# First layer of a two-layer convolution block: crossed additions in place of copies between partition halves

### Which function is being tuned?

```python
# layer 0: displaced by whole pixels, then a separable 3x3 kernel for each group of 8 channels
x = x + _L0_conv_ref(_gn(x), L0_conv_offset)
# layer 1: 7x7, 5x3, 3x5 and two separable depthwise convolutions and a bias
x = x + _L1_conv_ref(_gn(x), w77, b77, w53, b53, w35, b35, w7w, w7h, w5w, w5h)
```

### What was edited?

The first layer's second pair is no longer copied to the other half: TensorE reads it in place, so its result lands in PSUM on the opposite partition half. VectorE takes the duo back with three additions in place of one: one of 128 partitions for the first pair, and two of 64 partitions, of which each reads one half of PSUM and writes the other half of x. The tile `HS0`, its copies and TensorE's wait for them are gone.

```diff
-        HS0 = sb("HS0", [P, NQ, 2, PIX], f16)
...
-            def swap0(u, group, qs):
-                sp.wait_ge(lo0_ready, u * NQ + qs.stop)
-                sp.dma_start(HS0[upper, qs, :, :], HL0[lower, qs, :, 1, :]).then_inc(swapped0[group], 16)
-                sp.dma_start(HS0[lower, qs, :, :], HL0[upper, qs, :, 1, :]).then_inc(swapped0[group], 16)
-
...
-                if a == 2:
-                    if live(s + 1):
-                        swap0(s + 1, 0, slice(0, 2))
...
-                if a == 0:
-                    if live(s):
-                        swap0(s, 1, slice(2, 3))
...
-                dve.scalar_tensor_tensor(xduo(u, q), ps_l0[:, :, :].rearrange("p s n -> p (s n)"),
-                                         1.0 / (ACT_SCALE * L0_SCALE), xduo(u, q), ALU.mult, ALU.add)\
-                    .then_inc(x1_ready, 1)
+                v = xduo(u, q)
+                for to, rows, s in ((slice(0, P), slice(0, P), 0), (lower, upper, 1), (upper, lower, 1)):
+                    cols = slice(s * PIX, (s + 1) * PIX)
+                    ins = dve.scalar_tensor_tensor(v[to, cols], ps_l0[rows, s, :], 1.0 / (ACT_SCALE * L0_SCALE),
+                                                   v[to, cols], ALU.mult, ALU.add)
+                ins.then_inc(x1_ready, 1)
...
-                pe.wait_ge(swapped0[q // 2], 32 * (u + 1))
...
-                h, l = ((HL0[:, q, n, 0, :], HS0[:, q, n, :]) for n in range(2))
+                h, l = ((HL0[:, q, n, 0, :], HL0[:, q, n, 1, :]) for n in range(2))
```

More of the change, by code:

```diff
@@ L142, in conv_block_kernel @@
         hankel_loaded = [sem(f"hankel_loaded{n}") for n in range(2)]
-        swapped0 = [sem(f"swapped0_{n}") for n in range(2)]
         swapped1 = [[sem(f"swapped1_{n}{m}") for m in range(2)] for n in range(2)]
```

### Where does the old version spend its time?

One profiled execution on the slowest core, in us unless ns is written; L12 is line 12 of the kernel. 1 busy time (PEld: TensorE's weight loads), 2 busy tenths in 40 slices (PEclk: granted clock), 3 DMA queues, 4 the chain that ended last, 5 costly groups with the idle time before them and its releaser, 6 DMA issues.

```text
span 3547.4 us, 111383 instructions
## 1 busy us (share of the span) xinstructions
PE 2806.3 (79%) x47878; PEld 1696.0 (48%) x47878; DVE 2334.2 (66%) x5012; ACT 2048.2 (58%) x2951; POOL 1628.2 (46%) x777
## 2 busy tenths in 40 slices
PE   1677887887887878787788877887877888778888
PEld 0344454444554445454445444454544444445555
DVE  5666676666676666766666666666666666666774
ACT  2555655665655556665566555656655665556563
POOL 2444544444544444454445444544444444445443
PEclk9899999999999999999999999999999999999999
DMA  6798898999998888998989888999899888899985
GB/s 125 150 201 187 184 202 196 194 200 197 195 205 186 193 185 195 207 197 189 200 196 195 184 190 191 195 199 202 194 194 195 192 191 187 183 197 195 203 193 130
DMA packets 1918908, 673.35 MB, mean 190 GB/s; under 512 B 1696626, under 2 KB 1893458, under 8 KB 1918418
## 3 DMA queue, kind: packets, MB, share of 16 engines
q1 hardware_dynamic: 1918418, 666.22, 86.9%
HBM read 262.39 MB, written 202.33 MB: 131 GB/s over the span
## 4 chain that ended last, share of the span: by engine, by line
PE 29%; SPq 22%; DVE 18%; DMA 15%; ACT 6%; POOL 6%; issue 4%; DVEq 0%; POOLq 0%; ACTq 0%
DMA HS<-HL 14%; PE ps_l_a L681 10%; PE ps_l_b L681 10%; DVE BN L539 9%; SPq L207 8%; PE ps_l L681 7%; ACT N L374 5%; SPq L216 4%; SPq L228 4%; POOL HL L341 4%; DVE X L621 3%; POOL HL L336 2%; SPq L222 2%; DVE X L609 2%; ACT HL L408 1%
## 5 line engine op out<-in xcount | busy, mean ns | idle before, releaser
L374 ACT ACTIVATE N<-X,COEF 128x384 f32<-128x384 f32 x2048 | 1253.2, 694 | 347.7 <-POOL HL L336 200.0
L341 POOL TENSOR_TENSOR HL<-N,HL 128x1024 f16<-128x1024 f32 x384 | 815.7, 2139 | 1362.7 <-ACT HL L408 1362.7
L681 PE MATMUL ps_l_a<-HL,WT 64*64 64x488 f16 (+3 forms) x8064 | 972.3, 397 | 250.0 <-DMA HS<-HL 249.2
L681 PE MATMUL ps_l_b<-HL,WT 64*64 64x488 f16 (+3 forms) x8064 | 964.2, 394 | 224.4 <-DMA HS<-HL 223.7
L336 POOL TENSOR_TENSOR HL<-N,HL 128x1024 f16<-128x1024 f16 x384 | 816.9, 2134 | 535.0 <-ACT HL L393 508.5
L681 PE MATMUL ps_l_a<-HS,WT 64*64 64x488 f16 (+3 forms) x8064 | 969.6, 397 | 0.0
L539 DVE BATCH_NORM_STATS2 BN<-X 128x6 f32<-128x384 f32 x2048 | 964.7, 544 | 0.1
L681 PE MATMUL ps_l_b<-HS,WT 64*64 64x488 f16 (+3 forms) x8064 | 962.0, 395 | 0.0
L681 PE MATMUL ps_l<-HL,MY 64*64 64x504 f16 (+1 forms) x6912 | 826.1, 380 | 40.2 <-DVE X L609 21.2
L681 PEld LDWEIGHTS ps_l_a<-HL,WT 64*64 64x64 f16 x8064 | 557.3, 113 | 620.6 <-issue 354.4
L681 PEld LDWEIGHTS ps_l_b<-HL,WT 64*64 64x64 f16 x8064 | 556.4, 113 | 592.9 <-issue 332.0
(11 more groups left out here) (84 smaller groups left out, 773.0 us busy)
## 6 DMA issues: line engine op xcount, KB each, us to landing
X<-in_x_dram SPq DMA_DIRECT2D x768, 256.0 KB, 4.8
out_dram<-X SPq DMA_DIRECT2D x768, 256.0 KB, 4.3
HS<-HL SPq DMA_DIRECT2D x512, 256.0 KB, 5.4
HS<-HL SPq DMA_DIRECT2D x512, 128.0 KB, 3.8
HK<-hankel_scratch SPq DMA_DIRECT2D x192, 261.0 KB, 5.4
HM<-shift_scratch SPq DMA_DIRECT2D x64, 144.0 KB, 4.3
hankel_scratch<-N SPq DMA_DIRECT2D x1, 830.2 KB, 4.2
shift_scratch<-MHL SPq DMA_DIRECT2D x1, 144.0 KB, 7.9
```

Source lines behind the costliest of these rows:

```text
L341: pool.tensor_tensor(l, N1[:, q * DUO:(q + 1) * DUO], h, ALU.subtract).then_inc(lo1_ready, 1)
L374: ins = act.activation(dst[:, :, i, :], src[:, :, i, :], IDENT, scale=COEF[:, s % 2, 0, n:n + 1], bias=COEF[:, s % 2, 1, n:n + 1])
L681: ins = pe.matmul(o[:, :, x0:x1], weight(s, j)[rows, :], v[:, :, x0 + j - reach:x1 + j - reach], start=(t == 0), stop=(done is not None an ...
```

### How long did it take before?

| what | before |
|---|---|
| time, median of 3 runs (lowest to highest) | 3551.16 us (3546.42 to 3553.47) |
| the profiled execution: time, span | 3549.22 us, 3547.4 us |
| TensorE (PE) matmuls busy | 2806.3 us, 79% |
| VectorE (DVE) busy | 2334.2 us, 66% |
| ScalarE (ACT) busy | 2048.2 us, 58% |
| GpSimd (POOL) busy | 1628.2 us, 46% |
| the DMA queue's packets | 666.22 MB, 86.9% of 16 engines' span |
| copies between halves, both layers (HS<-HL) | 512 of 256 KB and 512 of 128 KB |
| loads of x, stores of the result | 768 and 768 of 256 KB |

### Did it help?

New time over old: 0.9647, so faster.

The changed kernel takes 3425.03 us (median of 4 runs, 3412.2 to 3425.87), the kernel before beside it 3552.31 us: a ratio of 0.9647 (95% interval 0.961 to 0.9684), about 127 us less. The forecast was 251 us less.

A forecast was written before the change was run, and what follows sets the result against it. The prediction took the kernel to be held by a ring of work, not one engine at its peak, with TensorE's 2806 us as floor. It summed 3551 - 370 + 123 to about 3300 us, range 3140 to 3480 us.

The forecast's parts named there:

- TensorE's busy time, which the forecast held for unchanged: TensorE's work over the whole run was to stay the same, its 2806 us of busy time remaining the floor.
- Copies that are hardly waited for matter through the others' waits: First layer's copies, waited for 18.6 us, delay the second layer's copies in the shared queue, whose waits are 249.2 and 223.7 us.
- the 15% by bytes: First layer's copies were put at 100.7 of 666.2 MB, 15% of the queue's traffic.
- Three quarters of the 492 us of waits for copies go, about 370 us: TensorE's waits for copies between partition halves, 492 us, were estimated to shrink by three quarters, about 370 us.
- land faster: Second layer's copies, 5.23 us to land in the unit shown, would land faster once the first layer's copies left the queue.
- Three additions of 512 columns for one of 1024 cost 0.96 us more: On VectorE, 1223 ns becomes three times 729 ns, 2187 ns, also with 64 partitions and crossed halves; 370 us over 384 additions.
- the additions were hidden: Most added VectorE time would hide, as TensorE needs the result only after six microseconds of second-layer matmuls.
- One addition per unit on the path, 123 us: One addition in each of 128 units stands ahead of the statistics opening the ring's next round: about 123 us more.
- The way to a slower end: Second layer's copies wait as before, two additions per unit land in the ring: 3700 us; chance of slower 0.10.

### Why the forecast had the direction right and the size wrong

The main cause of the measured outcome: without the first layer's copies the DMA queue carries 100.7 MB less and TensorE stands less for the second layer's copies. With the old single addition kept, in a kernel that leaves out the crossing, that alone took 263 us off (3278 us). The longer crossed additions then cost about 138 us of it, as TensorE waits longer for the matmul that sums the statistics and runs at a lower clock behind that wait. What is left is 125 us of the kernel before; 370 - 123 = 247 us were forecast.

The trace of the changed kernel splits the same outcome in another way. Waits for copies fell by 453 us, more than the 370 us forecast; but the wait for the sums' matmul rose by 254 us, twice the 123 us forecast for the path, and TensorE's busy time, which the forecast held for unchanged, rose by 72.5 us. The spans differ by 124.8 us. As the longer wait for the sums itself shortens the waits for copies, what the copies are worth is read below from the run without them and with the old addition.

**Copies that are hardly waited for matter through the others' waits: held.** TensorE waited 18.6 us for the first layer's own copies, yet their removal is worth 7.4%. With the copies issued in the same places but cut to one partition of 64, 6.8% were there already (3302 us), so it is nearly all their traffic and not their place in the queue. What the traffic does is seen on the queue: its packets took 86.9% of 3547.4 us before and 75.5% of 3422.6 us after, 16% less time, near the 15% by bytes.

**"Three quarters of the 492 us of waits for copies go, about 370 us": this step failed.** With the copies gone and the single addition kept, the waits fell from 491.5 to 226.3 us, which is 54%, and the time by 263 us. This term was 107 us too large, most of the forecast's error of 124 us. That wait and time fell by nearly the same is chance: of 270 us between the two spans 194 us are idle time, as the wait for the sums grew by 37 us meanwhile, and 76 us are busy time, as the second layer's matmuls went from 397 to 384 ns at a granted clock of 0.968 instead of 0.940.

The forecast also had it that the second layer's copies "land faster". They did so by little: the second copy of a pair, the one that TensorE waits for, took 4.9 us to land in the median before and 4.6 us with the first layer's copies gone, in the changed kernel and with the single addition. Over the 155 waits of the kernel before, that is an estimated 50 us of 265 us. In SyncE's order these copies still stand behind a store and a load. From 100 to 3200 us of the traces, the issue of a load held SyncE for some 1.2 us in the mean before, and for 1.0 us both with the single addition and no copies and with the copies cut to one partition. So the traces point to copies that are issued sooner, rather than to copies that land faster; the two were not tested apart.

In the changed kernel itself the waits for copies fell further, to 38.5 us. That is no further gain: TensorE now stands 474.1 us for the sums' matmul (220.5 us before), comes later to the second layer, and finds the copies landed. The two waits trade against each other, so terms that are simply added up cannot hold. With the first layer's copies still made, the longer additions cost 32 us (3572 us), and with the copies gone 138 us; taken in the other order, the copies' removal is worth 157 us instead of 263 us.

**Three additions of 512 columns for one of 1024 cost 0.96 us more: nearly held.** They took 3 x 688 = 2064 ns, 0.84 us more. Halves that cross and 64 partitions instead of 128 made no difference, as the forecast supposed. TensorE's direct wait for the result stayed as it was, 22.1 us against 21.2 us, so there the additions were hidden, as forecast. The Trainium skill, "Vector Engine (DVE) Microarchitecture Reference", section 3.8, lists instructions of 33 to 64 active channels as free to write either half of the partitions; the trace agrees, as the additions of 64 partitions cross over and take 688 ns like those of 128.

**One addition per unit on the path, 123 us: the number came near by chance, the step did not hold.** The forecast put one of a unit's three additions on the path. Two of a unit's three additions, 2 x 0.84 us, lie in VectorE's unbroken 14.7 us between the first duo's result and the sums of the unit shown. This lengthened the wait for the sums by 217 us against the run with the single addition, which waits for copies gave back nearly whole (188 us): TensorE idles 544 us with three additions and 547 us with one. What remains is 148 us of busy time that the forecast held for unchanged. Behind the longer wait the next first-layer duo runs at a granted clock of 0.50 and takes 4 us instead of 2 us; with a single addition the first layer's matmuls take 384 ns in the mean, with three 444 ns. With 56 added matmuls per unit, whose result is overwritten, that keep TensorE at work through the wait, the changed kernel took 3355 us at a clock of 0.988 instead of 0.909; in the kernel with the single addition, where the clock had been 0.968 all along, 28 such matmuls brought nothing (3307 against 3278 us). So about half of the additions' cost, 75 of 138 us, came back with the clock; what makes up the other half stays open. The low clock stands behind the wait and does not belong to the layer: with the sums' matmul moved behind the first layer of the next duo, the second layer was the slow one, and the kernel took 3541 us. The Trainium skill, "TensorE: Matmul & The Clock Gate", section "HAM oscillation — how this bites in real kernels", tells of matmuls that start at half rate behind each wait for data; the trace agrees, with 0.50 behind 2.97 us of standing still and 1.00 behind none.

**The way to a slower end did not come.** For 3700 us, the second layer's copies had to wait as before and two additions of each unit had to land on the path. The second happened, the first did not.

### What carries over to other kernels?

A copy that is hardly waited for can still be dear where a shared queue is nearly full: look at its share of the queue's bytes, and price its removal by a run without it, since only part of the others' waits goes with it. Where an engine with a fixed order has two waits in one ring, look for the second when the first goes: it is what the other engine's stretch has over this engine's own work, and what was added to that stretch here cost 32 us before and 138 us after. Count for a longer standstill of TensorE also the matmuls behind it at the lower clock, and do not expect to win by moving the wait alone: here that lost 3.6%.

### What did the runs show of the hardware that was not expected?

More matmuls made the kernel faster: 7168 added ones, 416.3 us of busy time, lifted the granted clock from 0.909 to 0.988 and took 2.1% of the kernel before off the time. The second layer's copies landed only 0.3 us sooner (the second of a pair, 4.6 us instead of 4.9 us in the median) when 15% of the queue's bytes were gone. An addition on 64 partitions took as long as one on 128, 688 ns. Nor does the issue shrink with the copy: at one partition of 64 the two copies of a pair occupied SyncE for 0.68 and 0.63 us at their issue in the median, where the full copies took 0.91 and 0.62 us. Cutting a copy's bytes to a 64th spared the DMA engines that traffic, but SyncE at most a quarter of an issue.
